# Attention projections ordered by channel half instead of by kind, with the first slots loaded in halves

**Profiler page.** How to read it: one execution, slowest core, us unless ns; L and a number is a source line. 1 busy time by engine, 2 the same in 40 slices (tenths; PEclk the granted TensorE clock), 3 DMA queues, 4 the chain that set the end, 5 groups by cost and what they waited for, 6 DMA issues and landing times.

```text
span 601.1 us, 7165 instructions; the slowest of 8 cores (592.7 to 601.1 us)
## 1 busy us (share of the span) xinstructions
PE 427.5 (71%) x2449; PEld 309.4 (51%) x2449; DVE 403.1 (67%) x863; ACT 213.8 (36%) x443; POOL 143.4 (24%) x149
## 2 busy tenths in 40 slices
PE   2364979997553789888978758995643825567897
PEld 2321433697342566666766546774522215245797
DVE  3797756482532665778667677797887889774332
ACT  2232512212022444854765510100224980362232
POOL 4300020430000500224224545457610045100100
PEclk9665979978567888978889687997755858577599
DMA  5400005598878654424005541769000007400000
GB/s 118 94 0 2 0 0 172 155 231 206 161 179 194 184 181 113 120 53 116 3 2 145 146 119 35 228 192 262 11 1 1 1 0 211 158 0 1 1 1 14
DMA packets 39003, 57.29 MB, mean 95 GB/s; under 512 B 6466, under 2 KB 34152, under 8 KB 37752
## 3 DMA queue, kind: packets, MB, share of 16 engines
q1 hardware_dynamic: 38536, 56.64, 35.4%
q10 hardware_dynamic: 432, 0.20, 0.1%
HBM read 39.80 MB, written 14.40 MB: 90 GB/s over the span
## 4 chain that ended last, share of the span: by engine, by line
PE 45%; DVE 27%; SPq 9%; issue 7%; DMA 6%; ACT 3%; POOL 2%; ACTq 0%; DVEq 0%; POOLq 0%
PE ps L1085 5%; PE ps L1154 4%; PE ps L929 3%; PE ps L1394 3%; SPq L525 3%; PE ps L1047 3%; PE ps L899 3%; PE ps L1384 3%; PE ps L917 3%; DVE arena L2189 2%; DMA arena<-in_L_ffn_b_dram 2%; SPq L548 2%; DVE nmx L1740 2%; PE ps L1138 2%; DVE arena L2048 2%
## 5 line engine op out<-in xcount | busy, mean ns | idle before, releaser
L1740 DVE TENSOR_REDUCE nmx<-ps 128x2 f32<-128x512 f32 x96 | 64.0, 681 | 70.0 <-PE ps L899 70.0
L1418 ACT ACTIVATE arena<-ps 128x512 f32<-128x512 f32 x96 | 56.0, 588 | 79.4 <-PE ps L917 78.8
L899 PE MATMUL ps<-k_slot,q_slot 112*128 112x256 f32 x192 | 49.5, 354 | 27.3 <-DMA q_slot<-scr_relw_low 18.1
L899 PEld LDWEIGHTS ps<-k_slot,q_slot 112*128 112x128 f32 x192 | 36.3, 232 | 36.6 <-issue 32.1
L917 PE MATMUL ps<-q_slot,k_slot 114*128 114x256 f32 x192 | 47.0, 332 | 4.2 <-DMA q_slot<-nmx_rows 3.5
L917 PEld LDWEIGHTS ps<-q_slot,k_slot 114*128 114x128 f32 x192 | 33.7, 217 | 9.2 <-DMA q_slot<-nmx_rows 3.9
L2048 DVE TENSOR_TENSOR arena<-arena 128x1728 f32<-128x1728 f32 x16 | 32.4, 2033 | 1.0 <-DMA arena<-v_rows 0.9
L810 POOL TENSOR_TENSOR arena<-arena 96x1536 f32<-96x1536 f32 x5 | 17.2, 3433 | 62.3 <-ACT arena L1543 62.3
L1085 PE MATMUL ps<-arena,wqkv 96*96 96x512 f32 x64 | 29.7, 628 | 1.6 <-DVE arena L1836 1.6
L929 PE MATMUL ps<-arena 128*32 128x256 f32 x384 | 30.8, 447 | 0.0
L1543 ACT ACTIVATE arena<-arena,dw_sb 96x256 f32<-96x256 f32 x60 | 26.6, 497 | 0.0
(11 more groups left out here) (331 smaller groups left out, 1025.6 us busy)
## 6 DMA issues: line engine op xcount, KB each, us to landing
arena<-v_rows SPq DMA_DIRECT2D x16, 864.0 KB, 7.5
k_slot<-scr_k_top SPq DMA_DIRECT2D x16, 192.0 KB, 4.2
q_slot<-scr_q_top SPq DMA_DIRECT2D x16, 192.0 KB, 5.0
arena<-in_L_ffn_w_dram SPq DMA_DIRECT2D x1, 2304.0 KB, 9.0
res<-in_x_dram SPq DMA_DIRECT2D x4, 384.0 KB, 6.2
scr_k_top<-arena SPq DMA_DIRECT2D x2, 768.0 KB, 4.3
scr_k_low<-arena SPq DMA_DIRECT2D x2, 768.0 KB, 4.5
scr_q_top<-arena SPq DMA_DIRECT2D x2, 768.0 KB, 4.3
```

What stands on the lines that cost most here:

```text
L899: last = nc.tensor.matmul(ps[:, SCORE_BANKS[j % 3], st * S:(st + 1) * S], q[0:-2, st * P:(st + 1) * P], k[0:-2, :], start=True, stop=True)
L1418: nc.scalar.activation(probs[:, i % 8, :], ps[:, 2 + i % 2, :], ACT.Exp).then_inc(a.p_ready, 1)
L1740: vec.tensor_reduce(mine, ps[:, SCORE_BANKS[j % 3], :].rearrange("p (t s) -> p t s", s=S), AX, ALU.max, negate=True).then_inc(a.mx_ready, 1)
```

**Old kernel.**

- time, median of 3 runs: 609.16 us (603.2 to 616.5)
- the profiled execution's own time: 602.88 us
- span of its slowest core: 601.1 us
- spans of the 8 cores: 592.7 to 601.1 us
- PE busy: 427.5 us (71%)
- DVE busy: 403.1 us (67%)
- ACT busy: 213.8 us (36%)
- POOL busy: 143.4 us (24%)
- chain that ended last: PE 45%, DVE 27%, SPq 9%, issue 7%, DMA 6%

**Reference program.**

```python
def _L1_conv_ref(x, w_qkv, b_qkv, w_proj, b_proj, rel_pos_h, rel_pos_w):
    # 8 images of 16x16 positions, 192 channels, 12 heads of 16
    qkv = x.reshape(B, S, C) @ w_qkv + b_qkv
    qkv = qkv.reshape(B, S, 3, nH, D).transpose(2, 0, 3, 1, 4)
    q, k, v = (qkv[0], qkv[1], qkv[2])
    attn = jnp.einsum('bnsd,bntd->bnst', q * scale, k)
    rel_h = jnp.einsum('bnhwc,hkc->bnhwk', r_q, Rh)
    rel_w = jnp.einsum('bnhwc,wkc->bnhwk', r_q, Rw)
    attn = (attn.reshape(B, nH, H, W, H, W) + rel_h[..., :, None] + rel_w[..., None, :]).reshape(B, nH, S, S)
    attn = jax.nn.softmax(attn, axis=-1)
    out = jnp.einsum('bnst,bntd->bnsd', attn, v)
    out = out.transpose(0, 2, 1, 3).reshape(B, H, W, C)
    return out @ w_proj + b_proj
```

**Change tried.** The units of the projections run half by half: queries, keys and both position terms of channels 0 to 95, then the same of channels 96 to 191, then the values. The tiles of one half lie together. The stores follow that order, and slot 0 is loaded in halves (20 loads in place of 10); the keys and queries of slot 1 are loaded ahead of the position terms. All position terms of the first half are stored whole; the later images of the second half's are stored after the loads of slot 2 have been issued. The two waits of the queue on the row maxima (max_loaded) are gone. GpSimd forms both remainders of the queries in blocks of 512 columns, and adds taps 256 columns at a time.

```diff
-        units = [(what, kc, n) for what in "kq" for kc in range(KC) for n in range(NBLK)]
-        Q_DONE = len(units)
-        units += [(what, kc, n) for kc in range(KC) for what in ("rh", "rw") for n in range(4)]
+        units = [(what, kc, n) for kc in range(KC) for what in ("q", "k", "rh", "rw") for n in range(NBLK)]
+        REL_FROM = [units.index(("rh", kc, 0)) for kc in range(KC)]
...
+            def load_half(slot, kc, names, first=0):
+
+                heads = slice(kc * HC, (kc + 1) * HC)
+                for j, name in enumerate(names):
+                    src = rel_rows(name)[kc] if "rel" in name else scr[name][kc * CH:(kc + 1) * CH, :].rearrange("(n d) s -> d n s", d=D)
+                    sp.dma_start(part_rows(slot, first + j)[:, heads, :], src[:, :, 0:S]).then_inc(att.loaded[0], 16)
...
-            sp.wait_ge(k_stored, 16 * 4)
-            sp.wait_ge(first_stored, 16 * KC)
+            store_q_top(0, a_stored)
+            store_keys(0, k_stored)
+            store_q_low(0, q_low_stored)
+            store_rel(0, "relh", a_stored)
+            store_rel(0, "relw", a_stored)
+
+            sp.wait_ge(k_stored, 16 * 2)
+            sp.wait_ge(a_stored, 16 * 5)
             load_constants(0)
-            load_keys(0)
-            store_rel(1, "relh", (FIRST, FIRST))
-            store_rel(0, "relw", (FIRST, FIRST), late_stored)
-            store_rel(1, "relw", (FIRST, FIRST), late_stored)
-
-            sp.wait_ge(early_stored, 16 * 6)
-            load_parts(0, q_slot[0], Q_PARTS, att.loaded[0])
-            load_biases(0, "relh")
-
-            sp.wait_ge(late_stored, 16 * 4)
-            load_biases(0, "relw")
+            load_half(k_slot[0], 0, K_PARTS)
+            store_q_top(1, b_stored)
+            sp.wait_ge(q_low_stored, 16)
+            load_half(q_slot[0], 0, Q_PARTS)
+            load_half(q_slot[0], 0, REL_PARTS, 3)
+            store_q_low(1, b_stored)
+            store_keys(1, b_stored)
             load_constants(1)
+            store_rel(1, "relh", first_stored, FIRST)
+
+            sp.wait_ge(b_stored, 16 * 4)
+            load_half(k_slot[0], 1, K_PARTS)
+            load_half(q_slot[0], 1, Q_PARTS)
+            store_rel(1, "relw", first_stored, FIRST)
             load_keys(1)
-            load_queries(1)
-
-            sp.wait_ge(att.max_loaded[0], 16)
-            store("relh_top", relh_top, 1, rest_stored, REST)
-            store("relh_low", relh, 1, rest_stored, REST)
-
-            sp.wait_ge(rest_stored, 16 * 2)
+            load_parts(1, q_slot[1], Q_PARTS, att.loaded[1])
+
+            sp.wait_ge(first_stored, 16 * 4)
+            load_half(q_slot[0], 1, REL_PARTS, 3)
+            load_biases(1)
             load_constants(2)
             load_keys(2)
-            sp.wait_ge(att.max_loaded[1], 16)
             load_queries(2)
-            for name, tile, kc in (("relw_top", relw_top, 0), ("relw_low", relw, 0), ("relw_top", relw_top, 1), ("relw_low", relw, 1)):
-                store(name, tile, kc, last_stored, REST)
-
-            sp.wait_ge(last_stored, 16 * 4)
+            store_rel(1, "relh", rest_stored, REST)
+            store_rel(1, "relw", rest_stored, REST)
+
+            sp.wait_ge(rest_stored, 16 * 4)
...
-                pool.tensor_tensor(taps[:, :, 0:half, :], taps[:, :, 0:half, :], taps[:, :, half:, :], ALU.add).then_inc(sp_depth, 1)
+                for kc in range(KC):
+                    for n in range(half):
+                        pool.tensor_tensor(taps[:, kc, n, :], taps[:, kc, n, :], taps[:, kc, half + n, :], ALU.add).then_inc(sp_depth, 1)
...
-                    pe.wait_ge(proj_act, u // 2)
-                    pe.wait_ge(proj_dve, u // 2)
+                    pe.wait_ge(proj_act, (u - NBLK) // 2)
+                    pe.wait_ge(proj_dve, (u - NBLK) // 2)
...
-                pe.wait_ge(att.loaded[b % 3], 16 * 10 * (b // 3 + 1))
+                pe.wait_ge(att.loaded[b % 3], 16 * 10 * (b // 3 + 1 + (b % 3 == 0)))
```

More of the change, by code:

```diff
@@ L175, in conv_attn_hybrid_kernel @@
         k_t, k_top, q_t, q_top, relh, relh_top, relw, relw_top = (
-            view((i + 1) * W, CH, [KC, TOK]) for i in range(8))
-        q_low1 = view(9 * W, CH, [TOK])
+            [view(W * (1 + 4 * kc) + at[kc] * TOK, CH, [TOK]) for kc in range(KC)]
+            for at in ((0, 0), (1, 1), (2, 3), (3, 2), (4, 4), (5, 5), (6, 6), (7, 7)))
+        q_low = view(9 * W, CH, [TOK])
         prob_t = view(0, P, [8, 2 * S])
@@ L289, in conv_attn_hybrid_kernel @@
         proj_mm, proj_act, proj_dve = map(sem, ("proj_mm", "proj_act", "proj_dve"))
-        k_stored, first_stored, early_stored, late_stored, rest_stored, last_stored = map(
-            sem, ("k_stored", "first_stored", "early_stored", "late_stored", "rest_stored", "last_stored"))
+        k_stored, q_low_stored, a_stored, b_stored, first_stored, rest_stored = map(
+            sem, ("k_stored", "q_low_stored", "a_stored", "b_stored", "first_stored", "rest_stored"))
         k_split, q_split, q_low_ready, relh_split, relw_split = map(
@@ L337, in conv_attn_hybrid_kernel @@
         NORM_AT, TAPS_AT, POINT_AT = 42, 45, 64
-        TAP_ADDS = 3
+        TAP_ADDS = KC * SPREAD // 2 + 2 * KC
         LAST_STEP = NB * NH + TAIL
@@ L510, in rel_views @@
             if what == "rh":
-                dst = relh[:, kc, :].rearrange("p (b h w) -> p b h w", h=IMG, w=IMG)[:, :, 4 * n:4 * n + 4, :]
+                dst = relh[kc].rearrange("p (b h w) -> p b h w", h=IMG, w=IMG)[:, :, 4 * n:4 * n + 4, :]
                 return dst, ps[0:CH, bank, :].rearrange("p (j b w) -> p b j w", j=4, w=IMG)
-            dst = relw[:, kc, :].rearrange("p (y w) -> p y w", w=IMG)[:, :, 4 * n:4 * n + 4]
+            dst = relw[kc].rearrange("p (y w) -> p y w", w=IMG)[:, :, 4 * n:4 * n + 4]
             return dst, ps[0:CH, bank, :].rearrange("p (j y) -> p y j", j=4)
@@ L529, in _, with rel_rows @@
                 sp.dma_start(v_rows.rearrange("(b r) c -> b (r c)", r=SP_)[:, row * C:(row + PAD) * C], zeros).then_inc(v_padded, 16)
+            def rel_rows(name):
+                return scr[name].rearrange("(d k n) s -> k d n s", d=D, k=KC)
             def store(name, tile, kc, done, cols=slice(0, TOK)):
[L533 to L537, removed]
+                dst = rel_rows(name)[kc] if "rel" in name else scr[name][kc * CH:(kc + 1) * CH, :]
+                sp.dma_start(dst[..., cols], tile[:, cols]).then_inc(done, 16)
             FIRST, REST = slice(0, 3 * S), slice(3 * S, TOK)
@@ L564, in _, with load_biases @@
             Q_PARTS, K_PARTS = ("q_top", "q_low", "q_top"), ("k_top", "k_top", "k_low")
-            def load_biases(b, of="rel"):
+            def load_biases(b):
                 for j, name in enumerate(("relh_top", "relw_top", "relh_low", "relw_low")):
-                    if of in name:
-                        sp.dma_start(part_rows(q_slot[b % 3], 3 + j),
-                                     scr[name][:, b * S:(b + 1) * S].rearrange("(d n) s -> d n s", d=D)).then_inc(att.loaded[b % 3], 16)
+                    sp.dma_start(part_rows(q_slot[b % 3], 3 + j),
+                                 scr[name][:, b * S:(b + 1) * S].rearrange("(d n) s -> d n s", d=D)).then_inc(att.loaded[b % 3], 16)
             def load_keys(b):
@@ L580, in load_queries, with store_keys, store_q_top, store_q_low @@
                 load_biases(b)
-            for kc in range(KC):
+            def store_keys(kc, done):
                 for n, (name, tile) in enumerate((("k_top", k_top), ("k_low", k_t))):
                     sp.wait_ge(k_split, 2 * kc + n + 1)
-                    store(name, tile, kc, k_stored)
-            for kc in range(KC):
+                    store(name, tile[kc], kc, done)
+            def store_q_top(kc, done):
                 sp.wait_ge(q_split, kc + 1)
-                store("q_top", q_top, kc, first_stored)
-            def store_rel(kc, which, cols, done=early_stored):
+                store("q_top", q_top[kc], kc, done)
+            def store_q_low(kc, done):
+                sp.wait_ge(q_low_ready, kc + 1)
+                store("q_low", q_low, kc, done)
+            def store_rel(kc, which, done, cols=slice(0, TOK)):
                 top, low, split = (relh_top, relh, relh_split) if which == "relh" else (relw_top, relw, relw_split)
@@ L623, in _ @@
-            load_queries(1)
-            sp.wait_ge(att.max_loaded[0], 16)
-            store("relh_top", relh_top, 1, rest_stored, REST)
-            store("relh_low", relh, 1, rest_stored, REST)
-            sp.wait_ge(rest_stored, 16 * 2)
+                    store(f"{which}_{part}", tile[kc], kc, done, cols)
+            def load_half(slot, kc, names, first=0):
[3 more added lines that the diff above has]
+                    sp.dma_start(part_rows(slot, first + j)[:, heads, :], src[:, :, 0:S]).then_inc(att.loaded[0], 16)
@@ new lines, in _ @@
+            REL_PARTS = ("relh_top", "relw_top", "relh_low", "relw_low")
+            store_q_top(0, a_stored)
```

(65 more changed lines are left out.)

**Estimate beforehand.** Transfers were taken to bound the stretch from the projections to image 2, TensorE idling 27.3 us; a 13 us gain there and nothing for the adds gave 609 - 13 = 596 us, put at 594 us for scatter, range 584 to 606.

**After the run.** Run time went down by 0.71%.

| | before | after |
|---|---|---|
| time, median | 605.99 us (602.75 to 623.09, 19 runs) | 601.88 us (597.27 to 604.09, 19 runs) |
| ratio | | 0.9929, 95% interval 0.9904 to 0.9953 |
| span of the profiled execution's slowest core | 601.1 us | 600.8 us |

The change makes the kernel 0.7% faster: 0.0071 times 605.99 is 4.3 us. Runs in which one die was slowed are left out of the ratio.

What follows compares the result with a forecast made beforehand.

Steps and rivals of the forecast that it cites:

- The base: Time of the whole kernel before the change, from which the forecast subtracted its gain: 609 us.
- What bounds the stretch: Between the projections and the attention's third image, transfers set the time; TensorE idles 27.3 us waiting for slots.
- The early stores: Half of all parts leave while the second half is computed, where transfer engines were only 0.52 busy.
- Slot 2 near 178 us against 196: Third slot's loading: 12.5 MB left near 120 us, at 233 GB/s 54 us, plus gaps, so complete near 178 us.
- The estimate of 12.5 MB: Data still to move for the slots once the first half is stored, near 120 us, estimated from tile sizes.
- the one rate, 233 GB/s: Transfer rate assumed for the 12.5 MB still to move: 191 GB/s divided by 0.82, taking 54 us.
- Slot 0 perhaps 5 us later: First slot's loading waits behind more traffic and comes no earlier, perhaps 5 us later, near 160 us.
- The way to the other side that the prediction named: Slot loading: slot 0 15 us late behind stores and slot 1's keys, image 2 no earlier; 611 us.
- Image 1's pass takes 14 us: Attention: image 1's pass takes 14 us after image 0's first products take 8, so image 2 starts near 183 us.
- "Nothing" for the adds: Tap adds on GpSimd, cut in six, add under 1 us per image where GpSimd waits anyway: no cost.

**Why the prediction was wrong.**

A slot holds what TensorE's score products of one image need: its keys, queries and position terms, loaded from HBM, and the constants that pick the position terms. Images 0, 1 and 2 wait for slots 0, 1 and 2.

The prediction was a gain of 13 us, all of it from the new order of projections, stores and loads, and none from the narrower adds. Measured was a gain of 4.3 us, all of it from the narrower adds, while the reordering costs time. The main cause of the measured outcome: with the adds of 256 columns alone the kernel before became 9.2 us faster (ratio 0.9847, 0.9807 to 0.9886); with the reordering alone it became 6.4 us slower (1.0106, 1.0037 to 1.0176). That the measured 601.88 us lies inside the stated range of 584 to 606 us is luck: two terms of opposite sign, both missed, nearly cancel. The base was also high, since the kernel before has a median of 605.99 us over 19 runs in place of 609.16 over three.

- **What bounds the stretch** was read rightly as the transfers: 27.3 us of waits for slots before the change, 30.2 us after it.
- **The early stores** came as said: between 110 and 122 us the transfers ran at 274 GB/s in place of 159.
- **"Slot 2 near 178 us against 196" failed.** Its last load was issued at 190.2 us, before the change at 189.9 us. The estimate of 12.5 MB is near what was moved; the step that failed is the one rate, 233 GB/s, for all of it. That rate is 191 GB/s over a busy share of 0.82, so it supposes that the transfer engines run full once the queue no longer stops between the slots. From 135 to 172 us they stayed 0.80 busy at 187 GB/s, and from 120 to 196 us they moved 174 GB/s, some 13.2 MB. The 0.8 MB of constants of each slot are one reason. They are read from 16 partitions of SBUF, and where they ran nearly alone the transfers moved 77 GB/s with the engines 0.71 busy; stores moved at 313 GB/s with 0.95. Read from HBM instead, with the same bytes and the same number of loads, they left slot 2's last load at 171.6 us, and the kernel took 589.93 us, 8.9 us less than the kernel after by the ratios (0.9783 and 0.9929).
- **"Slot 0 perhaps 5 us later" was mis-sized**: image 0 started 20.9 us later (156.6 to 177.4 us, mean of the cores). 12.7 us of it are slot 1's constants, keys and queries, put ahead of slot 0's last loads: moved behind them, image 0 started at 164.8 us. The rest was not tested; ahead of slot 0 the column terms of the first half are now stored for all eight images, where only three images' went before, and in that run's chain of waits a store of the second half's keys takes 10.8 us to land before slot 0's second half can be loaded. Since image 1 then waited 10.6 us, the kernel with slot 0 served first took 597.17 us (ratio 0.9892, 0.9852 to 0.9932), which is not clear of the kernel after (0.9904 to 0.9953).
- **The way to the other side that the prediction named**, slot 0 15 us late behind the stores and slot 1's keys, with image 2 no earlier, at 611 us, is close to what the reordering alone did: 608.77 us.
- **"Image 1's pass takes 14 us"**: it took 18.2 us (184.7 to 202.9 us). The 8 KB transfers of row maxima, for which the second score products wait, took 4 to 8 us, and on the slowest cores TensorE waited 5.3 us for them in this pass in place of 1.5. Before the change image 1 had first waited 8.3 us for its slot, time in which image 0's maxima could land; that this is the reason was not tested. So image 2 started 7.4 us later than before, where the prediction had it 13 us earlier.
- **"Nothing" for the adds failed, and in sign.** The prediction priced only GpSimd's own time, which did grow (3.43 to 4.15 us), and took the adds to be free because GpSimd waits there anyway. But while GpSimd's 1536-column add ran, VectorE's eight-column add on the row maxima was held to its end: 3.32 us in place of 0.61. That and the normalisations beside the 512-column adds (2.18 us in place of 1.07) are 3.8 us of VectorE in one image, on the path of the row maxima and of TensorE. VectorE's add was held so in three of the five images. From the first to the fifth image's adds, 83.1 us became 74.0 us in the kernel after, 73.9 us with the narrow adds alone, and 83.0 us with the wide ones put back.

On the last point the Trainium skill, page "SBUF — State Buffer", section "Who interferes with whom", says that a VectorE instruction with two SBUF inputs contends with a GpSimd instruction that reads SBUF, that the ports they share are an exclusive lock, and that the order of issue decides which of the two is blocked. The traces agree: 3.32 us beside an add of 3.43 us that had begun 0.14 us earlier, and 0.61 us beside six adds that took 4.15 us together. On the constants, the same page's section "Door 1: The DMA port swizzle" says that the rate of a transfer depends on how many of 16 ports its partitions reach, and its table gives partitions 0 to 15 four of them, with a limit of about 109 GB/s. Here the transfers moved 96 GB/s with the engines 0.89 busy from 124.0 to 129.5 us, the constants nearly alone. The run that moved the source to HBM doesn't tell few partitions from SBUF as a source, so that part is argued and not shown.

**What to carry to other kernels.**

An engine that "waits anyway" can still hold another: look for an instruction of VectorE whose longest duration is many times its usual one (here 3.32 us against 0.17), and see what GpSimd was running then. When transfers bound a stretch, price each kind by its own rate from a window in which it runs alone, and ask when the last byte that each consumer needs goes out, because advancing stores gained nothing here while slow transfers or another consumer's stood ahead of it. A merged wait need not be shorter than its parts: three waits of 27.3 us in sum became one of 30.2 us.

**What the runs showed of the hardware that was not expected.**

- GpSimd's add of 1536 columns held an eight-column add of VectorE that began 0.14 us after it for 3.32 us, to within 0.03 us of its own end. Six adds of 256 columns took 4.15 us where one of 1536 took 3.43 us, and let VectorE in between: its add took 0.61 us beside them and 0.17 us where no add ran.
- Four loads of 192 KB each with 16 rows of SBUF as their source, and one of 24 KB, held the queue for 7.0 us (122.6 to 129.6 us); with HBM as the source of the four it was 3.4 us.
- An 8 KB transfer on ScalarE's queue took 4 to 8 us to land while slot loads or stores were under way on SyncE's.
